# Probabilities of a head group four items behind the next group's maxima, and singly placed side work

### What is the reference?

```python
x = x + attn0(layernorm(x))   # x: (8, 512, 256), 16 heads of 16, ALiBi, causal
x = x + moe0(layernorm(x))    # 16 experts, top 2 (+ a shared one), inner size 128
x = x + attn1(layernorm(x))   # causal, no ALiBi
x = x + moe1(layernorm(x))    # 32 experts, top 8, weights cut at a cumulated 0.8, inner size 96
...
scores = jnp.einsum('bhqd,bhkd->bhqk', q, k) / jnp.sqrt(jnp.float32(HD))
...
attn = jax.nn.softmax(scores, axis=-1)
ctx = jnp.einsum('bhqk,bhkd->bhqd', attn, v)
```

### What was edited?

The list of `prob_scores` is shifted by `LAG` = 4 items against `max_scores`: in slot i of group G TensorE does maxima item i of G + 1 and probability item i - 4, so that four items of each group fall into the next group's slots. The transposes of the maxima move to slot 1. The stack transposes of G + 2 go to two slots of each group (`STACKS_AT`), the values, now of G - 1, to three or four slots (`VALUES_AT`, one entry for each key tile). q, k, v, context transposes (from group 1 to 2), the two halves of the projection (group 2 to 3) and the routing's transposes (from group 3 to group 0 of the next batch) get slots of their own. Logits and counts of the router move from the work banks to the values bank, with semaphores of their own, and counts one group later. On VectorE statistics, normalisation and the routing's steps are cut into functions that stand behind single items. GpSimd's scatters start one group later. The order in which maxima items visit heads changes, `ctxT_raw` has five places for four, and some small tiles are laid into `probs` to make room. The core of the diff, without `work_jobs` (the order of uses of the work banks, changed to match) and the cut-up functions:

```diff
--- before.py
+++ after.py
         GROUPS = H // 4
         ITEMS = 10
         NI = GROUPS * ITEMS
         WORK, MAXB, PROBB, CTXB = 0, 2, 4, 7
+        LAG = 4
+        STACKS_AT = ((4, 7), (6, 8), (4, 7), (5, 7))
+        VALUES_AT = ((7, 8, 9, 9), (6, 7, 8, 9), (6, 7, 8, 9), (6, 7, 8, 9))
 
         before = jobs_before(NG)
...
         def max_item(i):
 
 
-            if i in (0, 9):
-                head = i // 9
+            if i in (3, 5):
+                head = i // 5
                 return [(head, 1, 0, 2 * P), (head + 2, 1, 2 * P, 2 * P)]
-            head = (1, 0, 3, 2)[(i - 1) // 2]
-            return [(head, 3, 0, 4 * P)] if i % 2 == 1 else [(head, 0, 0, P), (head, 2, P, 3 * P)]
+            head, wide = {0: (0, True), 1: (0, False), 2: (1, True), 4: (1, False), 6: (2, True), 7: (2, False),
+                          8: (3, True), 9: (3, False)}[i]
+            return [(head, 3, 0, 4 * P)] if wide else [(head, 0, 0, P), (head, 2, P, 3 * P)]
 
         def prob_item(i):
 
...
@@ -382,16 +380,16 @@
                         power(b + 1)
                     if grp == 1 and not last:
                         add_bias(b + 1)
+                    if not (last and grp >= 1):
+                        complete_stacks(G + 3, (grp + 3) % GROUPS)
                     if grp == 3 and not first:
                         power_r(b - 1)
-                    if not (last and grp >= 1):
-                        complete_stacks(G + 3, (grp + 3) % GROUPS)
-                    r = b - 2 if grp >= 2 else b - 3
+                    r = b - 2 if grp == 3 else b - 3
                     if r >= 0:
-                        scatter(r, (grp + 2) % GROUPS, GROUPS)
+                        scatter(r, (grp + 1) % GROUPS, GROUPS)
 
             over_batches(batch)
-            for part in (2, 3):
+            for part in range(1, GROUPS):
                 scatter(NG - 3, part, GROUPS)
...
+            def exp_scores(s):
+
+                if s >= 0:
+
+                    act.wait_ge(scores_ready, s + 1)
+                    act.activation(probs[:, s // ITEMS % 2, s % ITEMS, :], psum[:, PROBB + s % 3, :], ACT.Exp,
+                                   scale=float(HD) ** -0.5).then_inc(probs_ready, 1)
 
             def copy_values(b):
 
...
@@ -455,40 +461,42 @@
             def batch(b, first, last):
                 for grp in range(GROUPS):
                     G = b * GROUPS + grp
-                    if not last or grp < 2:
-                        for u in range(2):
-                            copy_stacks(G + 2, u)
-
-                    if not (first and grp < 2):
-                        copy_ctxT(G - 2, (grp - 2) % GROUPS)
-                    for u in range(2):
-
-                        act.wait_ge(work_ready[u], ready(u, "max", G))
-                        act.activation(qT[:, 2 * grp + u, :], psum[:, WORK + u, :], ACT.Copy).then_inc(work_read[u], 1)
+                    ahead = not last or grp < 2
                     for i in range(ITEMS):
-                        n = grp * ITEMS + i
-
-                        act.wait_ge(scores_ready, b * NI + n + 1)
-                        act.activation(probs[:, grp % 2, i, :], psum[:, PROBB + n % 3, :], ACT.Exp,
-                                       scale=float(HD) ** -0.5).then_inc(probs_ready, 1)
-                        if grp == 0 and i == 5 and b >= 2:
-                            exps(b - 2)
-                        if grp == 1 and i == 0:
-                            if not last:
+                        exp_scores(G * ITEMS + i - LAG)
+                        if i == 0 and G >= 2:
+                            copy_ctxT(G - 2)
+                        if i == 0 and grp != 1 and not (last and grp >= 1):
+                            split_hi(G + 3, (grp + 3) % GROUPS)
+                        if i == 1:
+                            for u in range(2):
+
+                                act.wait_ge(work_ready[u], ready(u, "max", G))
+                                act.activation(qT[:, 2 * grp + u, :], psum[:, WORK + u, :],
+                                               ACT.Copy).then_inc(work_read[u], 1)
+                        if ahead and i in STACKS_AT[grp]:
+                            copy_stacks(G + 2, STACKS_AT[grp].index(i))
+                        if grp == 0:
+                            if i == 3 and b >= 2:
+                                transposed_hi(("routed", b - 2), sem["rT_hi_ready"])
+                            if i == 9 and not last:
                                 transposed_hi(("rows", b + 1), xT_hi_ready)
-                            copy_values(b)
-                        if grp == 2 and i == 3 and not first:
+                            if i == 9 and b >= 2:
+                                exps(b - 2)
+                        if grp == 1:
+                            if i == 0:
+                                copy_values(b)
+                            if i == 8 and not last:
+                                split_hi(G + 3, 0, b + 1)
+                        if grp == 2 and i == 9 and not first:
                             transposed_hi(("ctxT", b - 1), cT_hi_ready)
-                        if grp == 3 and i == 8 and not first and not last:
-                            transposed_hi(("routed", b - 1), sem["rT_hi_ready"])
-
-                        if i == (6 if grp == 1 else 0) and not (last and grp >= 1):
-                            split_hi(G + 3, (grp + 3) % GROUPS, b + 1 if grp == 1 else None)
 
             over_batches(batch)
-            copy_ctxT(NG * GROUPS - 2, GROUPS - 2)
+            for s in range(NG * NI - LAG, NG * NI):
+                exp_scores(s)
+            copy_ctxT(NG * GROUPS - 2)
             transposed_hi(("routed", NG - 2), sem["rT_hi_ready"])
...
@@ -750,45 +784,65 @@
                 for grp in range(GROUPS):
                     G = b * GROUPS + grp
                     nxt = (grp + 1) % GROUPS
-                    if grp == 0 and not last:
-                        row_stats(b + 1)
-                    if grp == 3 and not first:
-                        row_stats_r(b - 1)
+                    more = not (last and grp == 3)
                     for i in range(ITEMS):
-                        if not (last and grp == 3):
+                        if more:
                             row_maxima(b, G + 1, nxt, i)
+                        if grp == 0 and not last:
+                            if i in (0, 1):
+                                row_sums(b + 1, tiles[2 * i:2 * i + 2])
+                            if i == 2:
+                                row_stats(b + 1)
+                            if i in (3, 5):
+                                normalise(b + 1, tiles[i - 3:i - 1])
                         if grp == 0 and b >= 2:
                             if i == 4:
+                                transposed_lo(sem["rT_hi_ready"], (b - 2) * DC)
+                            if i == 6:
                                 shift_logits(b - 2)
+                        if grp == 1 and not last:
+                            if i == 0:
+                                transposed_lo(xT_hi_ready, (b + 1) * DC)
+                            if i == 3:
+                                qkv_free(b + 1)
+                            if i in (3, 4, 5, 6):
+                                copy_qkv(b + 1, i - 3)
+                        if grp == 1 and b >= 2:
+                            if i == 1:
+                                softmax_rows(b - 2)
+                            if i == 2:
+                                find_top(b - 2)
                             if i == 7:
-                                choose(b - 2)
+                                find_experts(b - 2)
                             if i == 8:
-                                mark_choices(b - 2)
-                        if grp == 1 and not last:
+                                copy_experts(b - 2)
+                        if grp == 2 and b >= 2:
+                            if i == 0:
+                                mark_choices()
                             if i == 1:
-                                transposed_lo(xT_hi_ready, (b + 1) * DC)
-
-                                dve.wait_ge(v_copied, b + 1)
-                            if i in (2, 3, 4, 5):
-                                copy_qkv(b + 1, i - 2)
-                        if grp == 1 and b >= 2 and i == 7:
-                            find_places(b - 2)
-                        if grp == 2 and not first:
+                                count_marks()
                             if i == 4:
+                                add_counts(b - 2)
+                            if i == 5:
+                                mark_places()
+                            if i == 7:
+                                find_places(b - 2)
+                        if grp == 2 and not first and i in (3, 6):
+                            norm_contexts(b - 1, i // 6)
+                        if grp == 3 and not first:
```

(193 more changed lines are left out.)

162 lines of the change are left out of this document (85 added, 77 removed).

### Where does the old version spend its time?

How to read it: one execution, slowest core, us unless ns; L and a number is a source line. 1 busy time by engine, 2 the same in 40 slices (tenths; PEclk the granted TensorE clock), 3 DMA queues, 4 the chain that set the end, 5 groups by cost and what they waited for, 6 DMA issues and landing times. The chain is left out here.

```text
span 2364.8 us, 48963 instructions
## 1 busy us (share of the span) xinstructions
PE 1779.9 (75%) x15020; PEld 1377.7 (58%) x15020; DVE 1432.4 (61%) x4297; ACT 1141.1 (48%) x2875; POOL 1021.7 (43%) x1792
## 2 busy tenths in 40 slices
PE   4889889888982898038988888888850699999900
PEld 3556566566652898025565665665540589999800
DVE  3566565565553776436576566575651577777778
ACT  1565545554540776015664454454410577777600
POOL 4232333433312466042234465465466266666600
PEclk9998887898885999568998788788865789999955
DMA  2000100100014665730001111111124666666588
GB/s 78 1 2 19 37 24 28 47 20 33 28 37 158 220 184 159 293 130 1 1 19 49 35 67 60 40 58 56 52 103 165 213 207 190 188 188 192 160 323 321
DMA packets 152511, 247.45 MB, mean 105 GB/s; under 512 B 22128, under 2 KB 114032, under 8 KB 152304
## 3 DMA queue, kind: packets, MB, share of 16 engines
q1 hardware_dynamic: 120816, 157.46, 20.7%
q0 software_dynamic: 31488, 87.20, 10.0%
HBM read 129.56 MB, written 115.02 MB: 103 GB/s over the span
## 5 line engine op out<-in xcount | busy, mean ns | idle before, releaser
L472 ACT ACTIVATE l_attn_probs<-psum 128x512 f32<-128x512 f32 x640 | 363.9, 598 | 353.5 <-PE psum L926 350.3
L1238 POOL DMA_INDIRECT slot_results<-l_slots_y,l_slots_to_row x368 | 360.3, 979 | 266.7 <-ACT l_slots_y L1267 140.8
L570 DVE TENSOR_REDUCE l_attn_neg_max<-psum 128x1 f32<-128x512 f32 (+2 forms) x768 | 360.0, 507 | 77.7 <-PE psum L906 58.5
L926 PE MATMUL psum<-l_attn_qT,l_attn_kT 52*128 52x512 f32 (+3 forms) x1024 | 338.9, 401 | 0.0
L370 POOL DMA_INDIRECT slot_rows<-l_attn_xr,l_keep_place_u x288 | 282.7, 982 | 109.9 <-issue 80.1
L906 PE MATMUL psum<-l_attn_kT,l_attn_qT 50*128 50x512 f32 (+3 forms) x1024 | 322.8, 412 | 0.0
L352 POOL TENSOR_TENSOR l_attn_q_stack<-l_attn_q_stack,all_ones 128x64 f32<-128x64 f32 x256 | 79.2, 310 | 498.7 <-ACT l_attn_k_stack L423 498.7
L565 DVE TENSOR_REDUCE l_attn_neg_max<-psum 128x2 f32<-128x512 f32 x128 | 87.9, 687 | 312.5 <-PE psum L906 312.5
L887 PE MATMUL psum<-all_mask_rows,all_mask_sel 64*128 64x128 bf16 (+2 forms) x1280 | 195.5, 249 | 59.4 <-DVE l_attn_neg_max L570 54.3
L887 PE MATMUL psum<-all_mask_rowsT,all_mask_sel 64*128 64x128 bf16 (+2 forms) x1280 | 213.9, 252 | 19.5 <-issue 16.7
L75 PE MATMUL psum<-l_slots_w_hi,l_slots_xT_hi 128*128 x672 | 213.5, 318 | 13.5 <-issue 12.2
(11 more groups left out here) (202 smaller groups left out, 4748.3 us busy)
## 6 DMA issues: line engine op xcount, KB each, us to landing
l_slots_xg<-slot_rows SPq DMA_DIRECT2D x368, 132.0 KB
l_combine_yk<-slot_results SPq DMA_DIRECT2D x80, 512.0 KB, 10.7
l_slots_w_lo<-w_experts SPq DMA_DIRECT2D x32, 320.0 KB, 4.4
x_mid<-l_attn_x SPq DMA_DIRECT2D x16, 512.0 KB
l_combine_x<-x_mid SPq DMA_DIRECT2D x16, 512.0 KB, 11.4
slot_rows<-l_attn_empty SPq DMA_DIRECT2D x50, 132.0 KB, 1.8
l_slots_w_lo<-w_experts SPq DMA_DIRECT2D x16, 384.0 KB, 4.9
slot_results<-l_slots_y,l_slots_to_row POOLq DMA_INDIRECT x368, 2.4
```

What stands on the lines that cost most here:

```text
L472: act.activation(probs[:, grp % 2, i, :], psum[:, PROBB + n % 3, :], ACT.Exp, scale=float(HD) ** -0.5).then_inc(probs_ready, 1)
L570: ins = dve.tensor_reduce(neg_max[:, t, head:head + 1], bank[:, col:col + w], X, ALU.max, negate=True)
L926: ins = pe.matmul(bank[:, col:col + w], stack_rows(kT, head, ROWS_ALL, t * P, (t + 1) * P), stack_rows(qT, head, ROWS_ALL, t * P, SEQ), st ...
L1238: pool.indirect_dma_start(keep.ys[0:NS * P + KC * NT * P], bass.IndirectOffsetOnAxis(to_row[:, n:n + 1], 0), y[:, n % YRING, :], None).the ...
```

### How long did it take before?

| | before |
|---|---|
| median of 3 runs (lowest to highest) | 2362.79 us (2362.17 to 2365.19) |
| profiled execution, and its span | 2366.74 us, 2364.8 us |
| PE busy (TensorE matmul) | 1779.9 us, 75% of the span |
| DVE busy (VectorE) | 1432.4 us, 61% |
| ACT busy (ScalarE) | 1141.1 us, 48% |
| POOL busy (GpSimd) | 1021.7 us, 43% |
| 120 to 660 us, layer 0's attention: PE busy | 480.8 us of 540 (89%) |
| the same stretch: mean granted TensorE clock | 0.87 of full speed |
| 360 to 420 us in it: PE, DVE, ACT, POOL busy | 53.6, 36.0, 27.9, 21.8 us of 60 |

### Did it help?

The edit cost 1.3% of the run time.

The change made the kernel slower: a median of 2393.39 us (2392.05 to 2393.86, 4 runs) against 2363.19 us before, ratio 1.0126, 95% interval 1.0108 to 1.0143. The profiled execution took 2392.97 us, its span is 2391.1 us.

What follows compares the result with a forecast made beforehand. TensorE bounds the attention stages; 33 us idle time and 22 us clock make 55 of 540 us, 137 us over both stages. New waits take a third, leaving 92 us: 2,270 us, 8 times in 10 between 2,190 and 2,345.

Steps and rivals of the forecast that it cites:

- That TensorE is the bound and no work is removed: Attention stages: TensorE is busy 480.8 of 540 us in layer 0; the change only moves work between places.
- The idle time, 33 us less in 540: Layer 0's 540 us: 26 us of stack and context transpose waits and a third of 22.7 us at maxima items go.
- single placement: Stack and context transposes: an item or more comes between steps following each other across engines, so their 26 us of waits go.
- The clock, 60 us less at the low level in 540: Layer 0's 540 us: of about 137 us at 1.2 GHz, 60 become full clock and shrink by a third, 22 us.
- New waits, a third of the gain: Attention stages: in-order ScalarE and VectorE, side work in item chains, maxima transposes and late scatters take a third, leaving 92 us.
- a quarter more of a batch's scatters stands ahead of the last router statistics: End of the stage: more scatters precede the last router statistics; counted among the new waits, with no size of its own.
- The way to the other side: Over 15 batches: slots wait, TensorE never runs densely, clock stays low, nothing won, about 2,410 us; slower was given 0.15.

### Why was the prediction wrong?

The forecast was 2,270 us, a gain of 92 us; the kernel took 2393.39 us, 30 us more than before.

**The main cause.** VectorE copies each q, k, v product out of its PSUM banks. The change placed this copy behind the reduce of a maxima item that TensorE makes only after that product, where before it stood behind one that TensorE had already made. So in every slot with q, k, v TensorE waits for maxima item, reduce and copy in a row before it may use the banks again: 1.4 us in each of 56 slots, some 79 us, the copies 4.3 us apart where they had been 2.8. With the copies alone moved one item earlier the new kernel took 2323.72 us, ratio 0.977 to the kernel before for 1.013 with the change, 79 us less. And in the old kernel the copies alone moved one item later cost 92 us (2464.75 us for 2372.84 on one chip). Without this one placement the change would have been a gain.

**That TensorE is the bound and no work is removed** was right for the groups of the attention stages. At layer 1's end it was not the bound: there GpSimd's order alone moved 9 us (below).

**The idle time, 33 us less in 540,** was wrong in sign: it rose from 59 to 91 us. The step that failed is the sentence that single placement puts an item or more between steps that follow each other across engines. It holds for TensorE's list alone. Whether a piece is hidden is set by where the other engine's half stands against what TensorE issues ahead of it, and the forecast did not lay VectorE's list beside TensorE's. Two waits that it named did shrink (reduces 22.7 to 3.3 us, contexts' transposes 10.4 to 4.0 us). But the waits of the stack and maxima transposes for split rows and contexts, which were to go, grew from 15.3 to 37.7 us, and the copies added 33.9 us (25.1 at the q, k, v products, 8.8 at the stack transposes). The splits have a milder form of the same fault: TensorE had at most one more maxima item to issue between the one they stood behind and the transposes that need the bank. With three splits one item earlier the kernel took 31 us less, and with copies and splits both earlier 2282.23 us, ratio 0.962. Even then TensorE idled 57 of 540 us: 23 us went to the stacked maxima, for which it had not waited before the change. The forecast named that loss among its new waits, and it alone is most of the 33 us.

The Trainium skill, "PSUM — Partial Sum Buffer", section "Engine vs sequencer instructions", says that VectorE's queue is strictly first in, first out, and that matmuls start and end in program order. The trace agrees: the q, k, v that were ready at 405.6 us were copied from 406.77 us, behind a reduce of 0.69 us that could not start until 406.16.

**The clock, 60 us less at the low level in 540,** was right in size: the mean clock went from 0.87 to 0.93, the low level from about 137 to 74 us. The worth of it was right too: 22 us in 540, by its own rows rather 23, is 55 us for both stages, and TensorE's busy time over the whole execution fell by 51 us (1779.9 to 1728.7) for the same matmuls. This gain covers most of the 77 us more that TensorE idled. It came with TensorE's new order: the mean was 0.92 to 0.94 with the copies, the splits or both moved back, and 0.87 in the old kernel with the copies late. Whether the lag or the single placement brought it was not tried.

**New waits, a third of the gain,** were far too small: they took all of it and 30 us. They were put in as a share, where each could have been read from the two lists.

With copies and splits both earlier the kernel gained 91 us on the kernel before (2282.23 us for 2372.84 on one chip), nearly the forecast's 92. That does not bear out its sum: 66 us of it are TensorE's busy time, for 55 forecast, and 21 idle time, for 82 forecast before new waits were taken off.

**The end of the stage:** "a quarter more of a batch's scatters stands ahead of the last router statistics" was right, and its price was never worked out. GpSimd stood idle for 23 us, the last 13 with the places of that batch known, and then had 28 scatters, 1.27 us from one to the next, to issue before the last power for the statistics. With seven of them put into the idle time, layer 1's end, from its last stack transpose to its last table of places, took 61.2 us for 70.1 (before the change 59.2). So of the 30 us 11 lie at this end, and 9 of them came back with the seven scatters; they appear in layer 1 alone, where a batch has 28 scatters and not 8.

**The way to the other side** that was named, a clock that stays low because no slot is dense, did not happen: the clock rose. The kernel became slower by waits, the main one at full clock.

**Layer 1's groups lost 15 us and layer 0's 5 us.** The trace puts the difference down to the splits: TensorE waited for them 45.2 us in layer 1 and 32.3 in layer 0. In layer 1 seven of GpSimd's scatters stand ahead of its small power for the next batch's statistics; VectorE's normalisation waits 2.3 to 2.5 us for that power (0.6 in layer 0), and the routing rows' split stands behind the normalisation. TensorE's wait for it is 5.6 to 8.3 us in the four batches with scatters ahead, and 3.3 us in one without. With the splits one item earlier, ahead of the normalisation, layer 1 came down by 22 us and layer 0 by 5. GpSimd's order itself was not tried there. In the longest of these waits one normalisation took 3.8 us where the others take 0.4; why is open.

### What carries over to other kernels?

When work is spread singly between the items of a loop, write down for each piece the order on both engines: the half on the other engine must stand behind an item that is issued ahead of the piece, not behind the one that follows it. One item too late puts the item, its reduce and the copy into the wait for the bank, each time: here 1.4 us in each of 56 slots. When an engine that works in order has long runs (GpSimd's scatters), look for the small steps behind them that other engines wait for: here a power that the split waited for, and the last power at the end of the stage, where there is no further work to hide it.

### What did the runs show of the hardware that had not been expected?

Regular gaps did not lower TensorE's clock while they lasted. In the slots with q, k, v TensorE idled 1.4 of 4.3 us, was busy 2.6 to 2.9 of every 4 us from 400 to 420 us, and the granted clock stayed at 1.00, the 2.4 GHz level, throughout, as it did in these slots of all 14 batches, and in those of the old kernel with the copies late; before the change a stretch with 2.5 of 4 us busy stood at 0.64. After a single stretch with 0.9 of 4 us busy (380 us) the clock fell, and stood at 0.60 and 0.50 in the next two stretches although TensorE was busy all of their 8 us. So the idle time and the low clock have to be read separately; why the clock held in the one case and not in the other was not isolated by a run. The Trainium skill, "TensorE: Matmul & The Clock Gate", section "A second HAM failure mode: psum-queue depth-cycling", tells of a kernel whose frequent short idles between groups of matmuls made the clock oscillate; here, within slots with a gap of 1.4 us each, it did not. Over the whole execution the old kernel with the copies late did have a lower clock (0.826 for 0.834) and 30 us more of TensorE's busy time, so that gaps are free of the clock is not shown.

A gain of the clock and a loss by idle time nearly cancelled: over the whole execution TensorE was busy 51 us less for the same 15,020 matmuls and idle 77 us more, and the two executions differ by 26 us.
